# Layer 1's down products in three fp16 passes, the first expert's load behind x, and reordered engine programs

### What is the reference?

```python
# layer 1; layer 0 has the same form: block-causal attention, 8 experts, top 2
xn = _layernorm(x)
s = _L1_attn_ref(xn, ...)            # 16 heads of 64, 4 x 512 rows of 128
...
def _L1_ffn_ref(x, router_W, router_b, sW1, sb1, sW2, sb2, eW1, eb1, eW2, eb2):
    shared = relu(xt @ sW1 + sb1) @ sW2 + sb2
    cw = top 3 of softmax(xt @ router_W + router_b), else 0     # 15 experts
    h = relu(einsum('nd,edh->neh', xt, eW1) + eb1)
    ye = einsum('neh,ehd->ned', h, eW2) + eb2                   # the down products
    return shared + einsum('ned,ne->nd', ye, cw)
...
x = x + s * silu(_L1_ffn_ref(xn, ...))
```

### What was edited?

The inner values of each of layer 1's experts are split into fp16 halves, by two new functions on ScalarE and GpSimd, and both of the expert's weight matrices are split, not the first alone. The down product then takes three fp16 passes for each of two tiles. The buffers for split weights hold 3 experts, not 4, and are released by the down product. The first expert's load in layer 0 is issued directly behind x. The programs of all engines in both layers are put in another order; the part of that order which the text speaks of is shown.

```diff
@@ experts1 @@
     hid = m.sb("e1_hid", [P, 2, OWN])
-    wh = kept.sb("e1_wh", [P, 4, C], F16)
-    wl = kept.sb("e1_wl", [P, 4, C], F16)
-    s = m.sems("e1", "w_high w_low a_ready hid_done down_done accumulated")
+    hh = m.sb("e1_hh", [P, 2, OWN], F16)
+    hl = m.sb("e1_hl", [P, 2, OWN], F16)
+    wh = kept.sb("e1_wh", [P, 3, 2, C], F16)
+    wl = kept.sb("e1_wl", [P, 3, 2, C], F16)
+    s = m.sems("e1", "w_high w_low a_ready hid_done hid_high hid_low down_done accumulated")
 
     def scalar_split(act, e, w_loaded):
         w_loaded(act, e)
-        if e >= 4:
-            act.wait_ge(s["a_ready"], e - 3)
-        nc.scalar.activation(wh[:, e % 4], w["e1"][:, e, 0], ACT.Copy).then_inc(s["w_high"], 1)
+        if e >= 3:
+            act.wait_ge(s["down_done"], e - 2)
+        nc.scalar.activation(wh[:, e % 3], w["e1"][:, e], ACT.Copy).then_inc(s["w_high"], 1)
 
     def gpsimd_split(pool, e):
         pool.wait_ge(s["w_high"], e + 1)
-        nc.gpsimd.tensor_tensor(wl[:, e % 4], w["e1"][:, e, 0], wh[:, e % 4], ALU.subtract
+        nc.gpsimd.tensor_tensor(wl[:, e % 3], w["e1"][:, e], wh[:, e % 3], ALU.subtract
                                 ).then_inc(s["w_low"], 1)
...
     def scalar_relu(act, e):
         act.wait_ge(s["a_ready"], e + 1)
         if e >= 2:
-            act.wait_ge(s["down_done"], e - 1)
+            act.wait_ge(s["hid_low"], e - 1)
         nc.scalar.activation(hid[:, e % 2, :], inner, ACT.Relu, bias=w["e1_b"][:, e:e + 1]
                              ).then_inc(s["hid_done"], 1)
 
+    def scalar_hidden_high(act, e):
+        act.wait_ge(s["hid_done"], e + 1)
+        if e >= 2:
+            act.wait_ge(s["down_done"], e - 1)
+        nc.scalar.activation(hh[:, e % 2], hid[:, e % 2], ACT.Copy).then_inc(s["hid_high"], 1)
+
+    def gpsimd_hidden_low(pool, e):
+        pool.wait_ge(s["hid_high"], e + 1)
+        if e >= 2:
+            pool.wait_ge(s["down_done"], e - 1)
+        nc.gpsimd.tensor_tensor(hl[:, e % 2], hid[:, e % 2], hh[:, e % 2], ALU.subtract
+                                ).then_inc(s["hid_low"], 1)
+
     def tensor_down(pe, e):
-        pe.wait_ge(s["hid_done"], e + 1)
+        pe.wait_ge(s["hid_low"], e + 1)
...
         for t in range(NO):
             cols = slice(t * P, (t + 1) * P)
-            ins = nc.tensor.matmul(out[:, t, :], hid[:, e % 2, cols], w["e1"][:, e, 1],
-                                   start=True, stop=True)
+            nc.tensor.matmul(out[:, t, :], hh[:, e % 2, cols], wh[:, e % 3, 1], start=True, stop=False)
+            nc.tensor.matmul(out[:, t, :], hh[:, e % 2, cols], wl[:, e % 3, 1], start=False, stop=False)
+            ins = nc.tensor.matmul(out[:, t, :], hl[:, e % 2, cols], wh[:, e % 3, 1],
+                                   start=False, stop=True)
         ins.then_inc(s["down_done"], 1)
@@ program: issue @@
             sp.dma_start(x[:], a["x"]).then_inc(ds["x"], 16)
+            load_gu(0)
             sp.wait_ge(mask_rest, 1)
             sp.dma_start(masks16[0:D0], a["masks"]).then_inc(ds["masks"], 16)
             sp.dma_start(whole["more"][:], a["more"]).then_inc(ds["more"], 16)
             sp.dma_start(rows[:], a["rows"]).then_inc(ds["rows"], 16)
-            for e in range(RING):
+            for e in range(1, RING):
                 load_gu(e)
@@ layer0, ScalarE's program @@
             moe["scalar_split"](act, 0, loaded["gu"])
+            moe["scalar_split"](act, 1, loaded["gu"])
             proj["scalar"](act, 0)
             proj["scalar"](act, 1)
-            scalar_values(act)
             route["scalar_exp"](act)
-            moe["scalar_split"](act, 1, loaded["gu"])
+            const_parts["scalar"](act)
+            scalar_values(act)
             scalar_last(act)
-            const_parts["scalar"](act)
@@ layer1, GpSimd's program @@
+            att["gpsimd_zeros"](pool)
+            route["gpsimd_high"](pool)
+            route["gpsimd_low"](pool)
             norm["gpsimd_constant"](pool)
-            route["gpsimd_preset"](pool)
             norm["gpsimd"](pool, 0)
             norm["gpsimd"](pool, 1)
+            att["gpsimd_v_ones"](pool)
+            route["gpsimd_preset"](pool)
             moe["gpsimd_split"](pool, 0)
             moe["gpsimd_split"](pool, 1)
-            route["gpsimd_high"](pool)
             moe["gpsimd_split"](pool, 2)
-            route["gpsimd_low"](pool)
-            att["gpsimd_zeros"](pool)
-            att["gpsimd_v_ones"](pool)
-            moe["gpsimd_split"](pool, 3)
+            moe["gpsimd_hidden_low"](pool, 0)
+            moe["gpsimd_hidden_low"](pool, 1)
             att["gpsimd_low"](pool, 0, 0)
             att["gpsimd_low"](pool, 0, 1)
+            moe["gpsimd_split"](pool, 3)
...
```

More of the change, by code:

```diff
@@ L1229, in _ @@
             moe["scalar_up"](act, 1)
+            proj["scalar"](act, 3)
             moe["scalar_split"](act, 2, loaded["gu"])
             later["scalar"](act, 0)
-            proj["scalar"](act, 3)
             moe["scalar_tanh"](act, 0)
+            moe["scalar_tanh"](act, 1)
+            moe["scalar_split"](act, 3, loaded["gu"])
+            later["scalar"](act, 1)
+            later["scalar"](act, 2)
             route["scalar_turn"](act)
-            moe["scalar_split"](act, 3, loaded["gu"])
             moe["scalar_up"](act, 2)
-            later["scalar"](act, 1)
-            moe["scalar_tanh"](act, 1)
             moe["scalar_tanh"](act, 2)
-            later["scalar"](act, 2)
-            later["scalar"](act, 3)
             att["scalar_rows"](act, 0)
@@ L1248, in _ @@
             moe["scalar_tanh"](act, 3)
-            later["scalar"](act, 4)
             proj["scalar"](act, 5)
-            later["scalar"](act, 5)
             att["scalar_exp"](act, 2)
+            att["scalar_exp"](act, 3)
             moe["scalar_split"](act, 4, loaded["gu"])
-            att["scalar_exp"](act, 3)
             moe["scalar_up"](act, 5)
-            moe["scalar_split"](act, 5, loaded["gu"])
             att["scalar_exp"](act, 4)
-            later["scalar"](act, 6)
             att["scalar_exp"](act, 5)
+            later["scalar"](act, 3)
@@ L1260, in _ @@
             moe["scalar_tanh"](act, 4)
             moe["scalar_tanh"](act, 5)
+            later["scalar"](act, 4)
+            att["scalar_rows"](act, 1)
             moe["scalar_up"](act, 6)
-            att["scalar_rows"](act, 1)
             att["scalar_kept"](act, 0)
+            moe["scalar_split"](act, 5, loaded["gu"])
             att["scalar_exp"](act, 6)
             moe["scalar_up"](act, 7)
-            proj["scalar"](act, 6)
-            proj["scalar"](act, 7)
             att["scalar_exp"](act, 7)
-            moe["scalar_split"](act, 6, loaded["gu"])
@@ L1271, in _ @@
-            att["scalar_exp"](act, 8)
+            later["scalar"](act, 5)
             moe["scalar_tanh"](act, 6)
             moe["scalar_tanh"](act, 7)
+            proj["scalar"](act, 6)
+            moe["scalar_split"](act, 6, loaded["gu"])
+            proj["scalar"](act, 7)
+            att["scalar_exp"](act, 8)
             att["scalar_exp"](act, 9)
+            moe["scalar_up"](act, 8)
+            later["scalar"](act, 6)
             later["scalar"](act, 7)
-            later["scalar"](act, 8)
@@ L1277, in _ @@
             att["scalar_exp"](act, 10)
-            moe["scalar_up"](act, 8)
-            moe["scalar_split"](act, 7, loaded["gu"])
+            moe["scalar_tanh"](act, 8)
             att["scalar_exp"](act, 11)
             moe["scalar_up"](act, 9)
-            later["scalar"](act, 9)
-            moe["scalar_tanh"](act, 8)
             att["scalar_rows"](act, 2)
             moe["scalar_up"](act, 10)
+            later["scalar"](act, 8)
+            moe["scalar_tanh"](act, 9)
             att["scalar_exp"](act, 12)
-            moe["scalar_tanh"](act, 9)
+            att["scalar_exp"](act, 13)
@@ L1288, in _ @@
             att["scalar_kept"](act, 1)
-            att["scalar_exp"](act, 13)
+            moe["scalar_tanh"](act, 10)
             att["scalar_exp"](act, 14)
+            later["scalar"](act, 9)
             later["scalar"](act, 10)
-            moe["scalar_tanh"](act, 10)
+            moe["scalar_split"](act, 7, loaded["gu"])
+            att["scalar_exp"](act, 15)
             moe["scalar_up"](act, 11)
-            att["scalar_exp"](act, 15)
             moe["scalar_tanh"](act, 11)
             att["scalar_exp"](act, 16)
+            moe["scalar_up"](act, 12)
@@ L1297, in _ @@
             att["scalar_exp"](act, 17)
-            moe["scalar_up"](act, 12)
+            later["scalar"](act, 11)
             att["scalar_rows"](act, 3)
             moe["scalar_up"](act, 13)
+            moe["scalar_tanh"](act, 12)
             att["scalar_exp"](act, 18)
@@ L1303, in _ @@
             att["scalar_exp"](act, 19)
-            moe["scalar_tanh"](act, 12)
-            later["scalar"](act, 11)
+            moe["scalar_tanh"](act, 13)
             later["scalar"](act, 12)
+            att["scalar_exp"](act, 20)
```

(160 more changed lines are left out.)

301 lines of the change are left out of this document (142 added, 159 removed).

### Where does the old version spend its time?

How to read it: one execution, slowest core, us unless ns; L and a number is a source line. 1 busy time by engine, 2 the same in 40 slices (tenths; PEclk the granted TensorE clock), 3 DMA queues, 4 the chain that set the end, 5 groups by cost and what they waited for, 6 DMA issues and landing times.

```text
span 183.7 us, 4810 instructions; the slowest of 8 cores (178.9 to 183.7 us)
## 1 busy us (share of the span) xinstructions
PE 167.2 (91%) x1825; PEld 108.2 (59%) x1825; DVE 138.3 (75%) x362; ACT 120.7 (66%) x215; POOL 114.5 (62%) x137
## 2 busy tenths in 40 slices
PE   7978868988899998999989978999999999999993
PEld 2343224643463646263667544688786978788892
DVE  0839699897989897766667679878868877793474
ACT  2256574775959695669853063986888778897911
POOL 8842187889595897658954350087338483579840
PEclk9997899999999999999999999999999999999999
DMA  4995100203943750001058000000000000000001
GB/s 124 187 291 208 50 29 8 91 26 36 317 140 74 167 130 4 0 11 52 0 168 346 4 2 0 4 0 4 2 4 0 4 4 0 0 4 4 4 4 32
DMA packets 8855, 11.61 MB, mean 63 GB/s; under 512 B 584, under 2 KB 7016, under 8 KB 8448
## 3 DMA queue, kind: packets, MB, share of 16 engines
q1 hardware_dynamic: 8688, 11.02, 21.3%
q10 hardware_dynamic: 144, 0.28, 0.5%
HBM read 11.13 MB, written 0.16 MB: 61 GB/s over the span
## 4 chain that ended last, share of the span: by engine, by line
PE 54%; DVE 14%; POOL 12%; issue 7%; DMA 7%; ACT 4%; SPq 1%; DVEq 0%; POOLq 0%; ACTq 0%
PE bank L1584 7%; PE bank L111 5%; DMA w_gu<-in_gu 5%; POOL e_up L712 4%; PE bank L1724 4%; PE bank L743 4%; PE bank L114 4%; PE bank L112 4%; PE bank L1589 3%; DVE a_top L511 3%; PE bank L121 3%; PE bank L1536 2%; POOL e_up L706 2%; DMA w_late<-in_late 2%; DVE a_sums L1550 2%
## 5 line engine op out<-in xcount | busy, mean ns | idle before, releaser
L1608 POOL TENSOR_TENSOR a_pl<-a_p,a_ph 128x1024 f16<-128x1024 f32 x16 | 33.9, 2136 | 20.8 <-ACT a_ph L1604 20.8
L561 ACT ACTIVATE a_pt<-bank 128x1024 f32<-128x1024 f32 (+2 forms) x24 | 21.2, 884 | 9.9 <-PE bank L548 9.8
L511 DVE TENSOR_REDUCE a_top<-bank 128x2 f16<-128x384 f32 (+2 forms) x24 | 19.0, 822 | 4.5 <-PE bank L478 2.7
L1550 DVE CUSTOM_DVE_ANT_1 a_sums<-bank,han 128x512 f16<-128x512 f32 x32 | 20.7, 684 | 0.5 <-PE bank L1536 0.3
L712 POOL TENSOR_TENSOR e_up<-e_up,e_gate 128x512 f32<-128x512 f32 x15 | 19.4, 1302 | 2.4 <-DVE e_gate L685 1.7
L1598 ACT ACTIVATE a_p<-bank 128x1024 f32<-128x1024 f32 x16 | 16.4, 1025 | 4.4 <-PE bank L1589 3.7
L743 PE MATMUL bank<-w_down,e_hid 128*128 128x128 f32 x128 | 16.2, 280 | 1.4 <-DVE e_hid L728 1.4
L706 POOL TENSOR_SCALAR e_up<-e_up 128x512 f32<-128x512 f32 x16 | 11.5, 716 | 9.0 <-ACT e_up L694 8.2
L743 PEld LDWEIGHTS bank<-w_down,e_hid 128*128 128x128 f32 x128 | 15.1, 191 | 2.5 <-DVE e_hid L728 1.8
L1604 ACT ACTIVATE a_ph<-a_p 128x1024 f16<-128x1024 f32 x16 | 16.4, 1052 | 0.1
L661 POOL TENSOR_TENSOR w_gul<-w_gu,w_guh 128x512 f16<-128x512 f32 x8 | 9.3, 1157 | 9.5 <-ACT w_guh L657 9.5
(11 more groups left out here) (251 smaller groups left out, 519.2 us busy)
## 6 DMA issues: line engine op xcount, KB each, us to landing
w_gu<-in_gu SPq DMA_DIRECT2D x8, 256.0 KB, 3.7
w_late<-in_late SPq DMA_DIRECT2D x16, 128.0 KB, 3.0
w_e<-in_e SPq DMA_DIRECT2D x2, 1024.0 KB, 7.0
han<-rb_scratch SPq DMA_DIRECT2D x1, 1536.0 KB, 7.9
w_down<-in_down SPq DMA_DIRECT2D x1, 1024.0 KB, 10.9
han<-rb_scratch SPq DMA_DIRECT2D x1, 1024.0 KB, 6.7
more<-in_more SPq DMA_DIRECT2D x1, 553.0 KB, 6.1
first<-in_first ACTq DMA_DIRECT2D x1, 269.5 KB, 4.5
```

Of the source, the lines that this page charges most:

```text
L511: ins = nc.vector.reduce_max(top[:, g % 2, i, 64 * pair:64 * pair + 64:32], smax[:, :, at:at + SEEN[i]], AXX)
L561: nc.scalar.activation(pt[:, c % 3, 2 * pair:2 * pair + 2, 0:w], st[:, :, 0:w], ACT.Exp, scale=scale).then_inc(s["exp_done"], 1)
L1550: ins = nc.vector.tensor_tensor_reduce(sums[:, a].rearrange("p (b n) -> p b n", b=2), smax[:, a].rearrange("p (b n) -> p b n", b=2), bias_ ...
L1608: nc.gpsimd.tensor_tensor(pl[:, p % 2, u], p32[:, p % 2, u], ph[:, p % 2, u], ALU.subtract).then_inc(s["lo_ready"], 1)
```

### How long did it take before?

| | |
|---|---|
| median of 3 runs | 184.54 us (184.27 to 184.83) |
| the profiled execution | 185.49 us, span 183.7 us on core 7 |
| spans of the 8 cores | 178.9 to 183.7 us |
| TensorE matmul busy | 167.2 us, 91% |
| VectorE busy | 138.3 us, 75% |
| ScalarE busy | 120.7 us, 66% |
| GpSimd busy | 114.5 us, 62% |
| chain of waits, by engine | TensorE 54%, VectorE 14%, GpSimd 12%, issue 7%, DMA 7%, ScalarE 4% |

### What did the forecast say?

TensorE was taken to bound layer 1 from 120 to 170 us, and ScalarE's wait for the first expert's load to set the start. Sum: 184.54 - 1.8 + 0.7 + 0.2 = 183.6 us, range 181.3 to 186.1.

### Faster or slower?

Run time went up by 4.8%.

The changed kernel takes 194.23 us in the median (191.4 to 194.9, 4 runs) against 184.41 us (182.82 to 184.83, 4 runs): a ratio of 1.0475, with a 95% interval of 1.0394 to 1.0556. (The ratio compares undisturbed runs alone, so it is not the quotient of the medians.) The profiled execution took 193.66 us, with a span of 191.9 us on core 2; its other cores took 185.6 to 189.3 us.

What follows compares the result with a forecast made beforehand.

Steps and rivals of the forecast that it cites:

- account of layer 1: Layer 1, 120 to 170 us: TensorE bounds, busy 49.95 of 50 us, against about 41 for ScalarE and 33 for GpSimd.
- the other reorderings: All order changes not priced separately: counted as nothing, with a spread of 1 us.
- The down products: Layer 1, TensorE: six fp16 passes, about 0.34 us, replace 0.45 in float32; 1.8 us less over 16 experts, nearly all on the path.
- new waits: Layer 1: ScalarE keeps some 3 us of slack, GpSimd 5, so queues in order make TensorE wait; 0.7 us charged.
- the copy: Layer 1, ScalarE: an added 128x256 copy per expert, 0.38 us by the like copy at L1856.
- the subtractions: Layer 1, GpSimd: an added 128x256 subtraction per expert, 682 ns.
- GpSimd's added work: Layer 1: a 682 ns subtraction and a split of 682 in place of 430 ns per expert, about 12 us.
- The load: Start: first load comes early, second lands about 12.5 us with its split ahead of the queries' signing; 0.2 us charged.
- the signing of the queries: Start, ScalarE (L396): begins near 13.1 us in place of 12.57, 0.4 us lost, partly given back later.
- The way to slower: Layer 1: copies and subtractions delay attention's splits (a_ph, a_pl), TensorE loses 3.2 us in place of 0.7: 186.1 us; slower 0.34.

### Why was the prediction wrong?

The prediction said 183.6 us, with a range of 181.3 to 186.1; the kernel took 194.23, 4.75% more than before by the ratio. Its account of layer 1, the part it worked out, came out close. The step that failed was the one that looked smallest, "the other reorderings I count as nothing, with a spread of 1 us": the new order of layer 0 cost 7 to 10 us.

**The main cause.** Layer 0 does the same work as before in another order, and its stretch, from the first `e_hid` (the inner values of its experts) to layer 1's first copy, went from 74.5 us on every core to 81.4 to 84.4 us. With layer 0's programs and the order of the loads put back, and layer 1 of the change kept, the kernel took 183.81 us, 0.989 times the kernel before.

The largest part is one instruction. The new order puts four GpSimd tensor_tensors (the last of the table work, two subtractions for `late_l`, the first sum) directly behind one another, where before the table work was followed by a product that waits for VectorE. VectorE's fourth `e_hid`, with two SBUF inputs, began 0.1 us behind the first of the four and lasted 4.08 in place of 0.68 us. The second down product stands behind it, so TensorE stood idle for 3.60 us, and its clock fell to half, so that the down product took 3.78 us in place of 2.05. With GpSimd made to wait for that `e_hid` behind the table work, it lasted 1.60 us and the kernel took 189.0 us; with one GpSimd tensor_scalar moved there and no wait added, again 1.60 us, and the kernel took 190.1.

The Trainium skill ("SBUF — State Buffer", section "Who interferes with whom") says that a VectorE instruction with two SBUF inputs contends with a GpSimd instruction that reads SBUF; the traces agree. Its "Summary: rules for kernel authors" has the second to issue fully blocked until the first finishes. The sixth `e_hid` agrees with that, on all eight cores: it was held for one tensor_tensor and got in ahead of the next, which stood directly behind. The fourth was held for three more, and here the measurement decides. Why it was passed over, and the sixth not, stays open. One difference is in the rows: the first operation of its run works on 16 partitions, those that hold the sixth on 128.

The terms, on cores by the same marks. Each is the step from one kernel to the next, with one thing taken away:

| term of layer 0's loss | us | from |
|---|---|---|
| fourth e_hid behind GpSimd's run, beyond the one operation under way | 2.4 | 80.1 us with matmuls on zeros in TensorE's wait and no fall of the clock; 77.7 with the tensor_scalar moved behind the table work, on its one core without a fall |
| TensorE's clock near 40 us, in and after the 3.60 us of idle time | 1.4 | 81.5 us in the changed kernel with that fall alone; 80.1 with the matmuls on zeros |
| GpSimd's split of the eighth expert and two late_l ahead of a product | 0.9 | 77.7 us as in the first row; 76.8 with GpSimd's wait behind the table work and this split behind the product |
| TensorE's clock near 82 us, on five cores | 1.8 | 83.3 us on the changed kernel's cores with one fall near 40 us and one near 82; 81.5 with the first alone |
| the rest of the order | 2.3 | 76.8 against 74.5 us before |

As each row begins where another ends, that they sum to 8.8 us (83.3 less 74.5) is no test of them. On the three cores of 84.0 to 84.4 us the clock stayed low near 40 us for twice as long as on the others, which is not in the table. In the rest, the same `e_hid` still takes 1.60 in place of 0.68 us; what else is in it was not tried, so 2.3 us of the loss have no cause shown.

**The down products.** The prediction gave them 1.8 us less on TensorE and 0.7 us of new waits, 1.1 us net. Layer 1's stretch fell from 75.9 to 74.7 us on every core, 1.2 us. The prices were close: six fp16 passes, 0.056 us apart, take 0.34 us of TensorE (0.34 forecast), the copy took 417 ns (380 forecast), the subtractions 683 and 673 (682 forecast). For GpSimd's added work over 14 experts the prediction wrote about 12 us where its own prices give 13.1; nothing hung on it. ScalarE and GpSimd were up to 19.2 and 19.3 us busy of 20. The 0.6 us between 1.8 and 1.2 is of the size charged for new waits, but which waits they are was not traced. This step held in its sum.

**The load.** The prediction said that the first load comes early, but that the second, with the same bytes before it, now holds up the signing of the queries. That is what the profile shows: a wait of 1.92 us for the second load until 11.78 us, where it was 1.93 us for the first until 12.03. The signing was forecast at 13.1 us in place of 12.57 (which is 0.5 us later, not the 0.4 that it wrote); on the slowest cores it began at 12.31 after and 12.57 before, and over the eight cores at 12.0 us on average after and 11.5 before. One core differs from another by 2 us and more in this, and the first `e_hid` came at 27.8 us on average in both kernels. So the 0.2 us charged is neither shown nor excluded.

**The way to slower.** It was named as the new copies delaying attention's own splits in layer 1, at 186.1 us. With layer 1's change alone the kernel took 183.81 us, and layer 1's stretch 1.2 us less than before, which rules it out. The real way to slower lay in the layer that was not looked at: the prediction read two stretches closely (the start and 120 to 170 us), and left the 75 us of layer 0's new order at a spread of 1 us.

### What carries over to other kernels?

Where a diff moves a GpSimd instruction, write down GpSimd's new run of instructions that wait for nothing, and look for a VectorE instruction with two SBUF inputs that is due in it and that TensorE waits for: it can be held for the whole run, here 3.4 us longer than alone, though elsewhere in the same kernel it was held for one instruction only. Here it got in at once when GpSimd waited behind the first instruction, or when a tensor_scalar came next. Price such a wait on TensorE with the clock: 3.6 us idle cost another 1.4 us by the fall of the clock. A reordering that changes no work still needs a range of its own size, and cutting every core at two or three marks shows in one table which part of a change gained and which lost.

### What did the runs show of the hardware that was not expected?

- A VectorE scalar_tensor_tensor with both inputs in SBUF took 4.08 us in place of 0.68 behind four GpSimd tensor_tensors that follow one another without a gap, on all eight cores, and 1.60 us where GpSimd waited behind the first of them. The Trainium skill ("SBUF — State Buffer", "Summary: rules for kernel authors") has the second to issue blocked until the first finishes; at this place it went on over the next three, and the measurement decides. Elsewhere on the same cores the same VectorE instruction got in between two tensor_tensors without a gap (1.16 and 1.45 us), and the second of them was the longer for it (1.72 in place of 1.25 us). So a run without a gap can hold it and need not; what decides is open.
- A GpSimd tensor_scalar (L706) started 0.09 us after the end of the tensor_tensor before it, without any wait, and with it in the second place `e_hid` took 1.60 us. Whether the gap or the kind of the instruction does it was not told apart.
- TensorE's clock fell to its half level (1.2 of 2.4 GHz) within the idle time of 3.60 us or up to 0.4 us behind it on all eight cores, and on none of them with matmuls on zeros in that time. The length of the wait isn't all of it: with a wait of 2.06 us near 80 us it fell on five cores of eight in the changed kernel, on all eight with GpSimd's pause and on three with the matmuls on zeros; with 1.22 us there it fell on none; but near 40 us, with a wait of 1.12 us, it fell on two of eight. Two cores with the same instructions and the same waits can differ by 1.6 to 1.9 us in this.
- Apart from those falls the cores are alike to 0.1 us over 75 us (74.4 to 74.5 before, 74.7 to 74.8 in layer 1 after), which is what made terms of half a microsecond measurable.
